# Row tiles ahead in VectorE's list, half groups between turns, and another order of the last groups

**Profiler page.** How to read it: one execution, slowest core, us unless ns; L and a number is a source line. 1 busy time by engine, 2 the same in 40 slices (tenths; PEclk the granted TensorE clock), 3 DMA queues, 4 the chain that set the end, 5 groups by cost and what they waited for, 6 DMA issues and landing times.

```text
span 1212.9 us, 42805 instructions; the slowest of 8 cores (1205.1 to 1212.9 us)
## 1 busy us (share of the span) xinstructions
PE 1117.2 (92%) x16096; PEld 719.0 (59%) x16096; DVE 686.4 (57%) x1523; ACT 1074.1 (89%) x2099; POOL 127.5 (11%) x237
## 2 busy tenths in 40 slices
PE   3699899999789999999999999999999998999963
PEld 2466677766455666677766677555555555555531
DVE  5424456553137786633347745577775673476665
ACT  5669799989998899999999998999999999999920
POOL 2212211110001110000000100010010010000000
PEclk9789999999999999999999999999999999999997
DMA  9347843638024632321222432243355233323221
GB/s 270 82 72 135 151 98 94 149 87 130 14 53 90 121 87 89 86 71 26 31 54 40 89 89 60 59 90 72 97 89 115 60 73 96 56 63 74 63 61 53
DMA packets 141589, 102.84 MB, mean 85 GB/s; under 512 B 116432, under 2 KB 121808, under 8 KB 141392
## 3 DMA queue, kind: packets, MB, share of 16 engines
q1 hardware_dynamic: 128720, 83.45, 27.6%
q0 software_dynamic: 12672, 16.65, 10.4%
HBM read 67.96 MB, written 28.84 MB: 80 GB/s over the span
## 4 chain that ended last, share of the span: by engine, by line
PE 75%; ACT 11%; issue 5%; DVE 4%; DMA 3%; POOL 1%; DVEq 0%; SPq 0%; POOLq 0%; ACTq 0%
PE psS L714 19%; PE psO L743 17%; ACT pt L917 11%; PE psF L795 10%; PE psF L818 9%; PE psF L827 8%; PE psF L772 5%; PE psF L783 5%; DMA xt<-x 2%; DMA wqb<-wq 1%; PE psS L717 1%; PE psS L886 0%; ACT lnxt L908 0%; PE psO L844 0%; DVE xt L1113 0%
## 5 line engine op out<-in xcount | busy, mean ns | idle before, releaser
L917 ACT ACTIVATE pt<-psS 128x512 bf16<-128x512 f32 x2048 | 1035.8, 629 | 62.2 <-PE psS L717 55.8
L743 PEld LDWEIGHTS psO<-vp,pt 128*128 128x128 bf16 x8192 | 315.7, 98 | 104.1 <-issue 27.6
L714 PE MATMUL psS<-qf,kfm 64*128 64x256 bf16 x2048 | 336.3, 272 | 23.1 <-ACT pt L917 21.6
L743 PE MATMUL psO<-vp,pt 128*128 128x65 bf16 x8192 | 340.9, 194 | 7.4 <-DVE ob L1006 4.5
L717 PE MATMUL psS<-qf,kfm 64*128 64x256 bf16 x2048 | 339.2, 273 | 0.1
L714 PEld LDWEIGHTS psS<-qf,kfm 64*128 64x128 bf16 x2048 | 141.4, 94 | 107.6 <-issue 68.8
L795 PE MATMUL psF<-wvt,lnxt 128*128 128x128 bf16 x2048 | 142.6, 224 | 0.7 <-DVE qf L964 0.4
L795 PEld LDWEIGHTS psF<-wvt,lnxt 128*128 128x128 bf16 x2048 | 121.2, 100 | 28.9 <-issue 25.1
L717 PEld LDWEIGHTS psS<-qf,kfm 64*128 64x128 bf16 x2048 | 134.4, 94 | 0.2
L818 PE MATMUL psF<-wut,aot 128*128 128x512 bf16 x480 | 128.2, 381 | 0.1
L827 PE MATMUL psF<-wft,lnx 128*128 128x512 bf16 x480 | 127.2, 381 | 0.0
(11 more groups left out here) (93 smaller groups left out, 711.0 us busy)
## 6 DMA issues: line engine op xcount, KB each, us to landing
xt<-x SPq DMA_DIRECT2D x54, 512.0 KB, 4.4
out<-xt SPq DMA_DIRECT2D x32, 512.0 KB, 3.3
o_b<-ob SPq DMA_DIRECT2D x56, 128.0 KB, 2.4
wvt<-wv POOLq DMA_DIRECT2D x16, 256.0 KB, 4.5
ln_b<-lnb SPq DMA_DIRECT2D x16, 256.0 KB, 3.9
wut<-x SPq DMA_DIRECT2D x4, 512.0 KB, 10.7
wft<-x SPq DMA_DIRECT2D x4, 512.0 KB, 18.4
wut<-wu POOLq DMA_DIRECT2D x8, 256.0 KB, 5.1
```

The source lines that it names most:

```text
L714: e.matmul(psS[:, ra + i * 256:ra + (i + 1) * 256], kfm[0:64, k0:k0 + 128], qf[0:64, q0:q0 + 256], start=(i == 0), stop=True, tile_positio ...
L743: m = e.matmul(ps[:, c0:c0 + 65], p[:, h * 512 + i * 256 + qb * 128: h * 512 + i * 256 + (qb + 1) * 128], vp[:, v0:v0 + 65], start=(kc == ...
L917: e.activation(pt[s % NP][:, h * 512:(h + 1) * 512], psS[:, r:r + 512], AF.Exp, scale=SCALE).then_inc(p_exp, 1)
```

**Starting point.**

- three runs: 1219.33, 1280.56, 1321.81 us (median 1280.56)
- profiled execution: time, span of the slowest core: 1214.54 us, 1212.9 us
- spans of the cores in it: 1205.1 to 1212.9 us, mean granted clock 0.977 to 0.982
- busy: TensorE, ScalarE, VectorE, GpSimd: 1117.2, 1074.1, 686.4, 127.5 us
- exponentials (L917): 1035.8 us busy, 629 ns each
- granted clock 40 to 50, 50 to 60, 60 to 80 us: 0.83, 0.69, 0.81
- granted clock 1180 to 1190, 1190 to 1200 us: 0.66, 0.69

**Computes.**

```python
# x: (16, 2048, 1024) f32; 16 heads of 64; weights 1024 x 1024
def attn(x):
    keys    = x @ triu(Wk).T
    queries = x @ tril(Wq).T
    values  = x @ Wv.T
    # per head: softmax(queries keys^T / 8) values
    return out @ Wu.T + bu
def ffn(x):
    pooled = x.reshape(*x.shape[:-1], 16, 64).sum(axis=-2)
    return x @ weight.T + pooled @ disha      # disha: (64, 1024)
x = x + layernorm(attn(layernorm(x)))
x = x + layernorm(ffn(layernorm(x)))
```

**Modification.** In the head, VectorE takes the statistics of rows 6, 8 and later ahead of evictions that stood before them, TensorE runs half groups (4 of 8 K products, 16 of 32 V products) between two turns, and the last K and V group of the first head pair (`("K", 0, 0, 3)`, `("V", 0, 0, 3)`) leave the head and become the fill of the first two bursts. In the timetable these two bursts take no other fill. The first two pairs of exponentials come after the last turned tile on ScalarE, and the first weight loads are issued one row tile earlier. In the tail, the transposes for the last attention result, then the four output products of tiles 30 and 31, come ahead of the two feed-forward products of tile 29, and VectorE's list is written out by hand for these.

```diff
--- before.py
+++ after.py
@@ -75,6 +75,7 @@
             for g in self.head[c]:
                 self.enter(g)
         self.dve, self.sp_at, self.pool_at = [], [], []
+        self.fill[0], self.fill[1] = [(("K", 0, 0, 3), 0, 8)], [(("V", 0, 0, 3), 0, 32)]
         self.run()
         self.sp = [it for _, _, it in sorted(self.sp_at, key=lambda v: v[:2])]
         self.pool = [it for _, _, it in sorted(self.pool_at, key=lambda v: v[:2])]
@@ -363,7 +364,6 @@
 
         for it in (("mk", 0, 0), ("mq", 0), ("mk", 0, 1), ("mq", 1)):
             done[it] = 0.0
-        self.dve += [("mk", 0, 1), ("mq", 1)]
         landed[("wv", 0, 1)] = 0.0
         for g in self.order:
             ended[g] = evicted[g] = 0.0
@@ -413,7 +413,10 @@
                     t = exped.get(2 * (a2 + i) + 1 - NRB, 0.0) + 0.1 - 0.235 * i
                     room = max(room, t - now["pe"] - 0.19 - 0.26 * m)
             left = max(debt, room + 0)
-            filled = 0.0
+            filled = sum(self.cost(g) * (hi - lo) for g, lo, hi in self.fill[k])
+            now["pe"] += filled
+            if k < 2:
+                left = 0.0
             for late in (False, True):
                 if late:
                     now["pe"] += 0.095
@@ -430,7 +433,7 @@
                         norm(s // 8, now["pe"])
                     if not 0.1:
                         continue
-                    left = room - filled - 0.1
+                    left = room - filled - 0.1 if k > 1 else 0.0
                 start = now["pe"] + (0.3 if late else 0.0)
                 while left > 0:
                     if cur is None:
@@ -472,21 +475,44 @@
         if cur is not None:
             self.fill[-1].append((cur, part, self.parts(cur)))
             evict(cur, now["pe"])
-        self.tail = [want[k].pop(0)[1] for k in "AYF" for _ in range(len(want[k]))]
         n0 = NIT - 2
-        self.tail += [("A", NG // 8 - 1)] + [("Y", n0 + i, h) for i in range(2) for h in range(2)]
-        assert not any(want.values()), want
+        self.tail = [want[k].pop(0)[1] for k in "AY" for _ in range(len(want[k]))]
+        rest = [want["F"].pop(0)[1] for _ in range(len(want["F"]))]
+        assert not any(want.values()) and rest[-2:] == [("F", n0 - 1, 0), ("F", n0 - 1, 1)]
+        self.tail += rest[:-2] + [("A", NG // 8 - 1)]
+        self.tail += [("Y", n0 + i, h) for i in range(2) for h in range(2)] + rest[-2:]
         for g in self.tail:
             self.enter(g)
-            if g[0] == "Y" and g[2] == 0:
-                force("Y", ("Yh", g[1] - 1))
+
+        def ev(*g):
+            evict(g, now["dve"])
+
+        def work(k, upto):
+            while chains[k] and chains[k][0][1] <= upto[1] and chains[k][0] != upto:
+                do(k)
+            if chains[k] and chains[k][0] == upto:
+                do(k)
+
+        for g in self.tail[:-6]:
             if g[0] == "F" and g[2] == 0:
                 force("Y", ("Yh", g[1]))
-                force("F", ("Ff", g[1] - 1))
-            now["pe"] += 1.7
-            evict(g, now["pe"])
-            if g[0] == "Y" and g[1] == n0:
-                drain(now["pe"] + 1.0)
+            ev(*g)
+        force("Y", ("Yh", n0 - 1))
+        force("F", ("Ff", n0 - 2))
+        ev("Y", n0, 0)
+        work("Y", ("Ya", n0))
+        ev("Y", n0, 1)
+        work("Y", ("Yn", n0))
+        ev("Y", n0 + 1, 0)
+        work("Y", ("Yh", n0))
+        work("Y", ("Ya", n0 + 1))
+        ev("Y", n0 + 1, 1)
+        work("Y", ("Ym", n0 + 1))
+        ev("F", n0 - 1, 0)
+        work("Y", ("Yn", n0 + 1))
+        work("F", ("Fa", n0 - 1))
+        work("Y", ("Yh", n0 + 1))
+        ev("F", n0 - 1, 1)
         for k in "MLwFY":
             while chains[k]:
                 do(k)
@@ -846,15 +872,19 @@
                                  start=(i == 0), stop=True, skip_group_check=True)
                 m.then_inc(tr_mm, 1)
 
-        first = [g for c in range(4) for g in tt.head[c]]
-        for tc in range(6):
-            turn(tc)
-        for i, g in enumerate(first):
-            group(g, 0, tt.parts(g))
-            for tc in range(6 + i, 7 + i) if i < 6 else range(2 * i, min(2 * i + 2, NTC)):
-                turn(tc)
-            if i in (4, 5):
-                s_step(i - 4)
+        K, Q, V = [[(k, 0, 0, c) for c in range(4)] for k in "KQV"]
+        Q[1] = ("Q", 0, 1, 0)
+        for i in (0, 1, 2, 3, 4, (K[0], 0, 4), 5, (K[0], 4, 8), 6, (Q[0], 0, 1), (V[0], 0, 16), 7,
+                  (V[0], 16, 32), 8, (K[1], 0, 4), 9, (K[1], 4, 8), (Q[1], 0, 1), 10,
+                  (V[1], 0, 16), "S", 11, (V[1], 16, 32), 12, (K[2], 0, 4), 13, (K[2], 4, 8), 14,
+                  (V[2], 0, 16), 15, (V[2], 16, 32)):
+            if i == "S":
+                s_step(0)
+                s_step(1)
+            elif isinstance(i, int):
+                turn(i)
+            else:
+                group(*i)
         e.wait_ge(tr_ev, 2 * NTC)
         for s in range(2, tt.bursts[0][1]):
             s_step(s)
@@ -921,10 +951,8 @@
         for tc in range(NTC):
             if tc + 1 < NTC:
                 normalise(tc + 1)
-            if tc in (11, 12):
-                exp(tc - 11)
             turned(tc)
-        for s in range(2, NG):
+        for s in range(NG):
             exp(s)
         for k in range(2):
             e.wait_ge(t_x, k + 1)
@@ -1033,23 +1061,25 @@
             e.tensor_scalar(f["nm"], f["mean"], -1.0, None, ALU.mult).then_inc(v_rdy, 1)
 
         e.memset(vp[:].rearrange("p (g c) -> p g c", c=65)[:, :, 64:65], 1.0).then_inc(ones_v, 1)
-        for tc in range(2):
-            ln1_head(tc)
-        e.wait_ge(ld_mask, 32)
-        e.tensor_mul(idn[:], mku[:], mkl[:]).then_inc(idn_v, 1)
-        for tc in range(2, 6):
-            ln1_head(tc)
-        mask_wk(0, 0)
-        mask_wq(0)
-        for tc in range(6, 8):
-            ln1_head(tc)
         first = [g for c in range(4) for g in tt.head[c]]
-        for i, g in enumerate(first):
-            evict(g)
-            if 8 + i < NTC:
-                ln1_head(8 + i)
-        e.wait_ge(ld_disha, 32)
-        e.tensor_copy(d2[:], ft[:]).then_inc(d2_rdy, 1)
+        for i in (0, 1, "idn", 2, 3, 4, 5, 6, "masks", 7, 8, "ev", "ev", 9, 10, "ev", 11, "ev", 12,
+                  "ev", "ev", 13, 14, 15, "d2", "ev", "ev", "next masks", "ev", "ev"):
+            if i == "ev":
+                evict(first.pop(0))
+            elif i == "idn":
+                e.wait_ge(ld_mask, 32)
+                e.tensor_mul(idn[:], mku[:], mkl[:]).then_inc(idn_v, 1)
+            elif i == "masks":
+                mask_wk(0, 0)
+                mask_wq(0)
+            elif i == "next masks":
+                mask_wk(0, 1)
+                mask_wq(1)
+            elif i == "d2":
+                e.wait_ge(ld_disha, 32)
+                e.tensor_copy(d2[:], ft[:]).then_inc(d2_rdy, 1)
+            else:
+                ln1_head(i)
 
         e.wait_ge(ld_bu, 16)
         for it in tt.dve:
@@ -1223,7 +1253,7 @@
             own.tick(e.tensor_tensor(f["rstd"], f["ve"], mhalf[:], ALU.pow))
             own.wait()
             e.tensor_tensor(f["nb"], f["nm"], f["rstd"], ALU.mult).then_inc(ln1_st, 1)
-            if tc in (1, 9):
+            if tc in (0, 9):
                 load_wk(0, tc // 8)
                 load_wq(tc // 8)
             if tc in (3, 11):
```

**Predicted.** The prediction took ScalarE's exponentials and TensorE, both nearly full, to bound the body, so savings count only at its ends. Head net 14.5 us plus tail 7 us took 21.5 us off some 1217 us: 1196 us, range 1186 to 1210.

**Effect.** New time over old: 0.9957, so close to no change.

The changed kernel takes 1210.89 us (median of 19 runs) against 1216.27 us before: 0.9957 of it, 95% interval 0.9944 to 0.9971. That is 5.4 us faster, a quarter of the forecast. The ratios here leave out executions in which one die ran at a lower granted clock and took longer; the medians do not. So this pair of traces shows no gain in all, and a loss read from it may be up to 5 us too large.

What follows compares the result with a forecast made beforehand.

Steps and rivals of the forecast that it cites:

- Head: earlier by 18 us: Before the body: last turned tile out at 49 to 51 us, second pair of score steps just behind it, 18 us earlier.
- Moved work: 3.5 us: In the body: one K and one V group and two pairs of exponentials moved in cost about 3.5 us, engines overlapping.
- Tail: 7 us: After the body: earlier first product and second tile's layernorm, TensorE then setting the end; net 7 us saved.
- The worst case named: Both ends and body: VectorE waits on late weights and TensorE, low TensorE clock, busier body; then about 1215 us.
- the sum: Whole kernel: 14.5 us net from the head plus 7 us from the tail, 21.5 us off, giving 1196 us.

**Why the prediction was wrong.**

**The outcome and its cause.** The kernel became 5.4 us faster (ratio 0.9957, interval 0.9944 to 0.9971) where 21.5 us were forecast. The head did gain 16.6 us in the mean of the cores and the tail 8 to 9 us, but a stall at 80 to 150 us in the body gave most of it back. GpSimd's list holds 16 weight loads that each wait for an exponential of a given number, and between them the rstd operations of the second batch's layernorm. In the changed kernel the rstds stood behind loads whose exponential came late. VectorE waited 19.7 us for GpSimd there (4.9 us before), with an eviction and a division behind it in its list, then TensorE waited for VectorE and ScalarE for TensorE, whose exponentials are the body's steady work: ScalarE's idle time from 80 to 150 us went from 6.9 to 25.4 us in the mean of the cores. With only the loads' places in that list moved 6 us later the changed kernel took 1196.7 us instead of 1210.9, and that wait fell to 2.6 to 3.8 us. With only the loads moved 3 us earlier, the kernel before took 13.8 us more. The K and Q weight loads stand in the same list, and a smaller part of the effect may come through them (VectorE waited 6.0 us for those weights there, 3.3 us before).

**How the change did it.** This part is read from the code; the run of the kernel before with its loads 3 us earlier shows the effect of the shift, not its origin. The timetable's model sets the loads' places by a fixed rule, the load tied to attention step s at s us. Everything else goes to where the model expects it. The change gives the first two bursts a K and a V group and nothing else, at 3.0 us each instead of 2.4 and 2.3, and the later fills differ too. The model's step 24 moves from 24.3 to 27.3 us, and the load tied to it stays at 24.0. The first rstd stands just behind that load in both kernels (24.1 before, 24.6 after), so it is not the order of these two that changed but when the load can go out. Over the first five rstds, the step that the load just ahead waits for is modelled between 1.5 us before the rstd and 0.6 us after it in the kernel before, 1.5 to 5.1 us after it in the changed kernel, and 0.2 to 5.0 us after it in the kernel before with the loads 3 us earlier.

**Head: earlier by 18 us.** Nearly right. The forecast put the last turned tile at 49 to 51 us and it was out at 52.1 on core 7, at 51.0 in the mean; the second pair of scores began 15.7 us earlier on core 7 and 16.6 us in the mean of the cores.

**Moved work: 3.5 us.** This is the step that failed. One K and one V group and two pairs of exponentials moved into the body were to cost it 3.5 us, a discount for overlap that no row backed. Only the amount of moved work was priced, not what moving it does to the order of the lists that the timetable writes. The body grew by 26.0 us in the mean (1085.9 to 1111.9 us; up to 5 us of it because the traced execution after was a slower one of its kind and the one before a faster one). With the loads 6 us later in GpSimd's list 9.3 us of growth were left (1095.2 us). Of these, 2.3 us are idle time of ScalarE before 80 us and about 0.8 us more work on ScalarE, together about what was charged. The other 6 us lie from 80 to 150 us, where one stall is new: VectorE waited up to 7.9 us for a row tile of the second batch (4.7 at most in the kernel before), with an eviction behind that wait, and ScalarE up to 8.4 us (2.2 before). What that stall costs stays open, as no run took it away.

**Tail: 7 us.** Right in size: 8.3 us on core 7, 8.9 us in the mean, and 8.0 us with the tail's order alone. Counted from the last attention result, the first product started after 1.5 us (1.3 forecast) and the second tile's layernorm ended 11.5 us earlier (12 forecast). One reason was off. TensorE was to set the end with final products of 5.7 and 5.0 us; they took 3.61 us each at a granted clock of 1.00 from 1190 to 1200 us (0.69 before in that stretch). TensorE now had the two feed-forward groups just ahead of them, where before it stood still for 5.43 and 7.00 us ahead of the two tiles' transposes. The last product was done by about 1199 us. VectorE came to its statistics at 1202.98 us, straight from tile 30's work: VectorE set the end. The Trainium skill, "TensorE: Matmul & The Clock Gate", section "What's actually happening", says that activity is what releases the clock; in this tail the trace agrees (1.00 behind the two groups, 0.69 behind the standstills).

**The worst case named.** The prediction named as its strongest counter-case that late weights, waits for TensorE in VectorE's list, a low clock and a busier body would give the rest back, at about 1215 us. The time came near it, but by another mechanism in the main: the one of VectorE's waits that grew most was for GpSimd (4.9 to 19.7 us on core 7). Two parts did occur in small: VectorE's waits for V products grew there from 4.1 to 11.1 us, and those for K and Q weights from 3.3 to 6.0 us. The clock followed the waits: in the changed kernel core 0 had 1.00 in every stretch from 50 to 90 us and 0.66 from 90 to 100 us, where TensorE had just stood still for 4.01 us behind an eviction, and again 0.66 in 120 to 130 and 140 to 150 us. With the loads moved 3 us earlier the kernel before fell to 0.86 to 0.93 from 100 to 150 us as well, and with the loads 6 us later the changed kernel rose from 0.81 to 0.95 from 80 to 150 us on core 7.

**Luck.** The changed kernel with the loads 6 us later took 1196.7 us, the very time that was forecast. That does not bear out the sum: in the mean the head gained about 2 us less than forecast, the tail 2 us more, and the body lost 9.3 us instead of 3.5; the kernel before also measured 1.6 us more beside this run (1217.86 us) than beside the change.

**What to carry to other kernels.**

When an instruction list is in order, look at what stands behind each long wait, on every engine, the idle ones too: GpSimd was busy 10% of the span and still set the pace. A cheap operation on a tight path (0.56 us here) must not stand behind an issue that is tied to a far-off event. When one part of a schedule is generated by a model and another part has fixed places, any change that shifts the model shifts them against each other; move both, or derive the fixed ones from the same clock. And price a faster head together with the body that follows it: measure the stretch behind the change, not only the stretch itself.

**What the hardware showed that was not expected.**

Two cores of one die (6 and 7) ran at a granted clock of 0.81 from 60 to 90 us in the changed kernel's profiled execution, while core 4 of the same die had 1.00 and core 5 had 0.98. Their TensorE was busy for all of the 30 us, so this is not the fall to the lower level that follows a pause. The Trainium skill, "TensorE: Matmul & The Clock Gate", section "Seeing it yourself", tells of a current limit that takes a whole die to 13/16 of full speed; the level agrees (0.81), the whole die does not. Cores 0 to 3, without this, had a longer body by about as much as cores 6 and 7 (28.7 us on core 0, 24.1 us on core 7), so the level does not explain the loss. It is not free either: from the body's start to 80 us ScalarE idled 6.9 us on cores 6 and 7 and 4.6 us on the others.
